# A ConvNeXt block and a windowed graph block on one core: the queue and the row chain reordered, the graph stage without loops on the four compute engines

**Profiler page.** How to read it: one execution, slowest core, us unless ns; L and a number is a source line. 1 busy time by engine, 2 the same in 40 slices (tenths; PEclk the granted TensorE clock), 3 DMA queues, 4 the chain that set the end, 5 groups by cost and what they waited for, 6 DMA issues and landing times.

```text
span 2187.2 us, 49786 instructions
## 1 busy us (share of the span) xinstructions
PE 1919.6 (88%) x16042; PEld 899.0 (41%) x16042; DVE 1521.0 (70%) x5840; ACT 1113.3 (51%) x2630; POOL 643.8 (29%) x407
## 2 busy tenths in 40 slices
PE   6998999999788898898888888888888888889886
PEld 2444555555333343343433333434343433434332
DVE  4222222222398889788888888888888888888897
ACT  0012444444465556565555555555555555656563
POOL 3002444444122322222222232222222222223232
PEclk9997999999799989899999999999999899989999
DMA  7872333333201111110111111111111111111010
GB/s 142 148 147 68 83 85 83 85 81 80 57 14 33 33 34 29 29 27 21 29 33 34 33 33 33 34 33 33 33 33 33 34 33 31 28 25 28 23 38 14
DMA packets 161305, 105.54 MB, mean 48 GB/s; under 512 B 120640, under 2 KB 158272, under 8 KB 160960
## 3 DMA queue, kind: packets, MB, share of 16 engines
q1 hardware_dynamic: 161088, 102.63, 20.5%
HBM read 54.40 MB, written 28.90 MB: 38 GB/s over the span
## 4 chain that ended last, share of the span: by engine, by line
PE 45%; issue 25%; ACT 12%; DVE 9%; POOL 6%; SPq 1%; DMA 1%; POOLq 0%; DVEq 0%; ACTq 0%
PE bank L867 7%; PE bank L1063 6%; PE bank L918 6%; PE bank L995 5%; ACT xam L494 4%; DVE red L783 4%; PE bank L926 4%; PE bank L892 3%; POOL hq L369 3%; POOL rn L361 2%; PE bank L1034 2%; ACT pb L510 2%; PE bank L1018 2%; PE bank L901 2%; DVE onehot L770 2%
## 5 line engine op out<-in xcount | busy, mean ns | idle before, releaser
L783 DVE TENSOR_REDUCE red<-bank 128x64 f32<-128x512 f32 x1176 | 751.6, 679 | 221.1 <-PE bank L1063 202.7
L510 ACT CAST pb<-bank 64x192 bf16<-64x192 f32 x1176 | 367.6, 313 | 391.7 <-PE bank L1034 361.5
L1063 PE MATMUL bank<-onehot,pb 128*32 128x512 bf16 x7056 | 517.3, 401 | 4.6 <-DVE red L783 4.0
L369 POOL TENSOR_TENSOR hq<-red,arena 128x384 f32<-128x384 f32 x196 | 201.8, 1029 | 548.5 <-DVE red L783 537.8
L350 POOL TENSOR_TENSOR rs<-ve,mhalf 112x16 f32<-112x16 f32 x56 | 162.4, 2899 | 351.6 <-DVE ve L689 351.6
L770 DVE TENSOR_SCALAR onehot<-slot 128x256 bf16<-128x256 bf16 x1568 | 244.2, 227 | 0.0
L1004 PE MATMUL bank<-arena,wqs 128*128 128x448 f32 x336 | 174.9, 605 | 55.3 <-DMA arena<-yb 51.6
L1063 PEld LDWEIGHTS bank<-onehot,pb 128*32 128x32 bf16 x7056 | 137.3, 97 | 183.4 <-issue 84.6
L361 POOL TENSOR_TENSOR rn<-nv,mhalf 128x28 f32<-128x28 f32 x28 | 135.9, 4854 | 219.3 <-DVE nv L742 219.3
L867 PE MATMUL bank<-arena,toep 120*120 120x448 f32 x384 | 161.6, 582 | 21.4 <-DVE arena L621 21.4
L1034 PE MATMUL bank<-pb,nidentb 128*128 128x192 bf16 x784 | 139.0, 261 | 38.8 <-ACT pb L510 38.8
(11 more groups left out here) (92 smaller groups left out, 2570.0 us busy)
## 6 DMA issues: line engine op xcount, KB each, us to landing
arena<-yb SPq DMA_DIRECT2D x336, 56.0 KB, 2.0
arena<-in_x SPq DMA_DIRECT2D x24, 392.0 KB
ht<-conv_d SPq DMA_DIRECT2D x112, 84.0 KB
xt<-in_x SPq DMA_DIRECT2D x112, 84.0 KB
x_d<-x1o SPq DMA_DIRECT2D x112, 84.0 KB
ht<-x_d SPq DMA_DIRECT2D x112, 84.0 KB
xt<-x_d SPq DMA_DIRECT2D x56, 168.0 KB, 3.2
out<-x1o SPq DMA_DIRECT2D x112, 84.0 KB, 2.0
```

The source lines that it names most:

```text
L369: nc.gpsimd.tensor_tensor(hq[:, :, :, :], red[:, k, :, :, :], qs[:, b, :, wx, :].unsqueeze(1).broadcast_to([128, 2, T, NN]), ALU.add).then ...
L510: last = nc.scalar.copy(pb[64 * u:64 * u + 64, k, part, :, :, u, :], src[64 * u:64 * u + 64, :, :, :])
L783: nc.vector.tensor_reduce(red[:, k, h, t, :], src, axis=mybir.AxisListType.X, op=op).then_inc(s["red_done"], 1)
L1063: last = mm(bank[32 * q:32 * q + 32, (k + t) % 2, :], pb[:, k, part, g, c, :, :].rearrange("p u o -> p (u o)"), onehot[:, k, g, :, :].rear ...
```

**Starting point.**

| | us |
|---|---|
| median of 3 runs | 2190.81 (2185.35 to 2200.28) |
| the profiled execution, its own time | 2189.12 |
| its span, first to last instruction | 2187.2 |
| PE, DVE, ACT, POOL busy in the span | 1919.6, 1521.0, 1113.3, 643.8 |

**Computes.**

```python
def layer0(x):                                   # dim = 24
    h = depthwise_conv7x7(x, conv_w) + conv_b
    h = layernorm_over_channels(h) * ln_g + ln_b
    h = gelu(h @ w1 + b1)                        # 24 -> 96
    h = h @ w2 + b2                              # 96 -> 24
    return h * layer_scale + x

def layer1(x):                                   # windows of 8 x 8 = 64 nodes, K = 9
    y = (conv1x1(x, fc1_w) + fc1_b) * fc1_s + fc1_t
    nodes = windows(y)                           # (32 * 49, 64, 24)
    xn = nodes / norm(nodes)
    idx = top_k(-(|xn|^2 - 2 xn xn^T + |xn|^2), 9)
    x_j = nodes[idx]
    feat = concat(nodes, x_j - nodes)
    h = max_over_k(gelu((feat @ ew.T + eb) * es + et))     # 48 channels
    return (conv1x1(windows_back(h), fc2_w) + fc2_b) * fc2_s + fc2_t + x
```

**Change tried.** The layout of `x1_d` becomes 128 partitions, so that a store or a load of x1 is one DMA. `load_y2` has eight DMAs in place of twelve, two of them with group 3's rows written three times from one source. In SP's queue `load_y2` stands ahead of `load_iter`, which is moved two iterations further ahead; `load_res` has four DMAs. Of the four copies into xam, ACT keeps two, and POOL makes the others as a multiplication of its own (rnt by yb), each behind the one-hots of its slot. The row chains move: `norm` and DVE's `norms` earlier in slot 0, all of `turn_norm` and both `take_norm` in slot 1, `square_xa` later in slot 2, `halfsq` earlier in slot 3; node terms 0 to 4 stand in slots 0 to 2 rather than 1 to 4; `fc2` gp 1 is spread over slots 4 and 5. The loops of PE, ACT, DVE and POOL in the graph stage become Python loops, so their code is written out; SP keeps its loop.

```diff
-        x1_d = nc.dram_tensor("x1_d", (NI, G, 2 * C, L), F32, kind="Internal").ap()
+        x1_d = nc.dram_tensor("x1_d", (NI, 128, 2, L), F32, kind="Internal").ap()
...
             def store_x1(i, b):
                 sp.wait_ge(x1_dn, 2 * (i + 1))
-                for g in range(G):
-                    sp.dma_start(x1_d[i, g, :, :].rearrange("(u c) l -> c u l", u=2),
-                                 x1o[32 * g:32 * g + C, 2 * b:2 * b + 2, :]).then_inc(x1_out[b], 16)
+                sp.dma_start(x1_d[i, :, :, :], x1o[:, 2 * b:2 * b + 2, :]).then_inc(x1_out[b], 16)
...
             def load_iter(i, b):
...
+                sp.dma_start(x1t[:, b, :, :], x1_d[i, :, :, :]).then_inc(x1t_in[b], 16)
...
             def load_res(i, b):
                 at_least(sp, s["fin_done"], 2 * (i - 1))
+                rows = x1_d[i, :, :, :].rearrange("(gp h c) u l -> h u c gp l", gp=2, h=2)
                 for h in range(2):
-                    sp.dma_start(x1r[64 * h:64 * h + 2 * C, b, :, :],
-                                 x1_d[i, h:G:2, :, :].rearrange("g p l -> p g l")).then_inc(x1r_in[b], 16)
+                    for u in range(2):
+                        sp.dma_start(x1r[64 * h + C * u:64 * h + C * (u + 1), b, :, :], rows[h, u, 0:C, :, :]
+                                     ).then_inc(x1r_in[b], 16)
...
-        QS_AT = (((), ()), ((0,), (1,)), ((2,), (3,)), ((), ()), ((), (4,)), ((), ()), ((), (5,)))
+        QS_AT = (((), (0,)), ((1,), (2,)), ((3,), (4,)), ((), ()), ((), ()), ((), ()), ((), (5,)))
...
             def load_y2(i, b):
                 sp.wait_ge(s["y_done"], 2 * (i + 1))
-                for t in range(T):
-                    for blk in range(4):
-                        g, u = (t, 3)[blk // 2], blk % 2
-                        sp.dma_start(y2[32 * blk:32 * blk + 32, b, t, :, :], yb[32 * g:32 * g + 32, b, u, :, :]
+                for u in range(2):
+                    for t in range(T):
+                        sp.dma_start(y2[32 * u:32 * u + 32, b, t, :, :], yb[32 * t:32 * t + 32, b, u, :, :]
                                      ).then_inc(y2_in[b], 16)
+                    sp.dma_start(y2[64 + 32 * u:96 + 32 * u, b, :, :, :].rearrange("c t w i -> c t (w i)"),
+                                 yb[96:128, b, u, :, :].rearrange("c w i -> c (w i)").unsqueeze(1).broadcast_to([32, T, L])
+                                 ).then_inc(y2_in[b], 16)
...
-            with sp.Fori(0, NI // 2 - 2) as j:
+            load_iter(3, 1)
+            load_y2(2, 0)
+            load_iter(4, 0)
+            with sp.Fori(0, NI // 2 - 3) as j:
                 for b in range(2):
-                    load_iter(2 * j + (b + 3), 1 - b)
-                    load_y2(2 * j + (b + 2), b)
+                    load_y2(2 * j + (b + 3), 1 - b)
+                    load_iter(2 * j + (b + 5), 1 - b)
                     store_iter(2 * j + b, b)
                     load_res(2 * j + (b + 2), b)
...
@@ the gpsimd block
+            def spread_xa(i, b, g):
+                pool.wait_ge(s["xa_done"], 2 * (i + 1))
+                at_least(pool, s["dist_mm"], WX * (i - 1))
+                nc.gpsimd.tensor_tensor(xam[32 * g:32 * g + 32, b, :, :, g, :], rnt[32 * g:32 * g + 32, :, :, :],
+                                        yb[32 * g:32 * g + 32, b, :, :, :].rearrange("p u w i -> p w u i"), ALU.mult
+                                        ).then_inc(s["xam_pool"], 1)
+                pool.wait_ge(s["xam_pool"], 2 * i + (g - 1))
...
@@ pool_slot, behind scale_y(i + 1, ..., 1)
+                if ahead1 and pre and wx in (2, 3):
+                    pool.wait_ge(s["onehot_done"], n + 2)
+                    if wx == 3:
+                        pool.wait_ge(s["addq_done"], n)
+                    spread_xa(i + 1, (b + 1) % 2, wx)
...
-            with pool.Fori(1, NI // 2 - 1) as j:
+            for j in range(1, NI // 2 - 1):
...
@@ act_slot, behind the copy to slot
+                if pre and wx == 2:
+                    square_xa(i + 1, (b + 1) % 2)
                 if pre and wx in (2, 3):
-                    for g in (2 * wx - 4, 2 * wx - 3):
-                        spread_xa(i + 1, (b + 1) % 2, g)
+                    spread_xa(i + 1, (b + 1) % 2, wx - 2)
                 if pre and wx == 1:
-                    take_norm(i + 1, 0)
+                    for h in range(2):
+                        take_norm(i + 1, h)
...
-            with act.Fori(1, NI // 2 - 2) as j:
+            for j in range(1, NI // 2 - 2):
...
@@ dve_slot
+                if pre and wx == 0:
+                    norms(i + 1)
                 if pre and wx == 1:
                     spread_norm(i + 1)
                 if gather:
                     reduce(n, r % 2, 1)
...
-                if pre and wx == 0:
-                    norms(i + 1)
                 if gather:
                     reduce(n, r % 2, 2, top8s=G * (n + 4) if ahead3 else 0)
...
-            with dve.Fori(1, NI // 2 - 1) as j:
+            for j in range(1, NI // 2 - 1):
...
@@ pe_slot
-                if pre and wx == 2:
-                    turn_norm(i + 1, (4,))
+                if pre and wx == 0:
+                    norm(i + 1)
                 if pre and wx == 3:
                     halfsq(i + 1, bn, 0, 0)
                 if ahead3:
                     dist(n + 3, i + (wx + 3) // WX, r3 // WX, r3 % WX)
                 if gath:
                     gather(n, k, 1)
                 if ahead1:
                     subtract(n + 1, 1 - k, 0, s["hi_done"], s["res1_mm"])
-                if pre and wx == 0:
-                    norm(i + 1)
-                if pre and wx == 2:
-                    turn_norm(i + 1, (5, 6))
                 if pre and wx == 3:
                     halfsq(i + 1, bn, 0, 1)
+                    halfsq(i + 1, bn, 1, 0)
                 if post and wx == 4:
                     fc2(i - 1, bn, 0)
+                if post and wx == 5:
+                    fc2(i - 1, bn, 1, (1,))
...
                 if ahead2:
                     ranks(n + 2)
                 if pre and wx == 1:
-                    turn_norm(i + 1, (0, 1, 2, 3))
+                    turn_norm(i + 1, range(WX))
                 if pre and wx == 3:
-                    halfsq(i + 1, bn, 1, 0)
+                    halfsq(i + 1, bn, 1, 1)
+                if post and wx == 4:
+                    fc2(i - 1, bn, 1, (0,))
                 if post and wx == 5:
-                    fc2(i - 1, bn, 1)
+                    fc2(i - 1, bn, 1, (2,))
                 if early and wx == 5:
                     fc1(i + 2, b, j + 1, 0)
                 for e in qb:
                     node_terms(i + 1, bn, j + b, e)
-                if pre and wx == 3:
-                    halfsq(i + 1, bn, 1, 1)
...
-            with pe.Fori(1, NI // 2 - 1) as j:
+            for j in range(1, NI // 2 - 1):
...
```

More of the change, by code:

```diff
@@ L300, in _ @@
             for b in range(2):
-                sp.wait_ge(x1_out[b], 16 * G * (NI // 2 - 1))
+                sp.wait_ge(x1_out[b], 16 * (NI // 2 - 1))
                 sp.wait_ge(ctr_d, NSTEP - 2 + 2 * b)
@@ L310, in _ @@
             for b in range(2):
-                sp.wait_ge(x1_out[b], 16 * G * (NI // 2))
-            with sp.Fori(0, NI // 2 - 2) as j:
+                sp.wait_ge(x1_out[b], 16 * (NI // 2))
+            load_iter(3, 1)
+            load_y2(2, 0)
+            load_iter(4, 0)
+            with sp.Fori(0, NI // 2 - 3) as j:
                 for b in range(2):
-                    load_iter(2 * j + (b + 3), 1 - b)
-                    load_y2(2 * j + (b + 2), b)
+                    load_y2(2 * j + (b + 3), 1 - b)
+                    load_iter(2 * j + (b + 5), 1 - b)
                     store_iter(2 * j + b, b)
                     load_res(2 * j + (b + 2), b)
+            load_y2(NI - 3, 1)
             load_iter(NI - 1, 1)
+            store_iter(NI - 6, 0)
+            load_res(NI - 4, 0)
+            load_y2(NI - 2, 0)
+            store_iter(NI - 5, 1)
+            load_res(NI - 3, 1)
+            load_y2(NI - 1, 1)
             for b in range(2):
-                load_y2(NI - 2 + b, b)
                 store_iter(NI - 4 + b, b)
@@ L406, in _ @@
                 scale_y(0, 0, k)
+            for g in (2, 3):
+                spread_xa(0, 0, g)
             for n in range(3 * WX):
                 pool_slot(n, n // WX, (n - WX) // (2 * WX), n % (2 * WX), add=n > 0, post=n >= WX)
-            with pool.Fori(1, NI // 2 - 1) as j:
+            for j in range(1, NI // 2 - 1):
                 for r in range(WX, 3 * WX):
@@ L587, in _ @@
                 take_xb(0, 0, u)
-            for g in range(G):
+            for g in range(2):
                 spread_xa(0, 0, g)
@@ L707, in residual @@
                 dve.wait_ge(x_in[r % NBUF // 2], 16 * G * (old + 1))
-                at_least(dve, x1_out[r % NBUF // 2], 16 * G * old)
+                at_least(dve, x1_out[r % NBUF // 2], 16 * old)
```

(14 more changed lines are left out.)

9 lines of the change are left out of this document (2 added, 7 removed).

**Estimate beforehand.** Loop iterations of 57.86 us were DVE's 48, some 4 waiting for PE, and 5.56 of branch and y2 stalls. Steady iterations: 52.3 + 0.75 - 2.5 + 0.15 = 50.7; total 2189 - 177 = 2012 us, forecast's own range 1980 to 2042.

**Effect.** Faster: a run takes 7.0% less time than it did.

The changed kernel takes 2038.99 us in the median (2036.98 to 2041.6, four runs), the kernel before 2191.1 beside it: a ratio of 0.930 (95% interval 0.927 to 0.934). The profiled execution took 2036.98 us (span 2035.2).

The account below looks back on a forecast made before the run.

Parts of the forecast that it names:

- Loops and queue: PE's back edges and y2's wait in SP's queue go; each of 24 loop iterations falls to 52.3 us, 133 us in all.
- y2 just in time: y2's eight DMAs land 7.1 us after make_y, node term 0 ready at 7.4; upper end 9.7, a wait of 2.3.
- Rival 2: Node term 0 waits 2.3 us for y2 each iteration, 1 us more from a lowered clock; 2085 us named, chance 0.12.
- Slot 0: Norm moved to the front and node term 0 at the slot's end cost +0.75 us an iteration, bounds 0 to 2.05.
- Slots 3 to 5: PE's lateness for DVE shrinks as copies and matmuls move: -2.5 us an iteration, bounds 0 and -3.44.
- POOL and DVE: POOL's operations holding DVE change by +0.15 us an iteration; the two new multiplications, 2.12 us each, cost zero.
- The sum: A steady iteration of 50.7 us saves 172 over 24; iterations 0, 1 and 26 together 3, the start 1.7: 2012 us.
- What would show it: Signs: graph-stage clock 1.00, no PE branch of microseconds, y2 wait under 0.5 us; wrong if iterations stay over 52 us.
- rival 5: Straight code arrives too late, each fetched block holding PE 3.71 us: 65.5 us an iteration, 2410 us; chance 0.03.
- rival 3: POOL's two new multiplications hold DVE, 4.2 us an iteration: 2125 us; chance 0.05.
- rival 1: Only the stalls go, the order inside slots gives nothing: 52.3 us an iteration, 2054 us; chance 0.14.
- Rival 4: DVE alone is left, its waits for PE vanish in all slots: 48.1 us an iteration, 1944 us; chance 0.08.

Follow-up runs that it names:

- e8: Kernel before with loops of PE, ACT, DVE and POOL written out and SP's queue as changed, order inside slots kept: 2054.35 us, ratio 0.937.
- e2: Kernel before with only the loops of PE, ACT, DVE and POOL written out: 2182.38 us, ratio 0.997.
- e3: Kernel before with only SP's queue as changed (y2's eight DMAs at the head, load_iter two iterations further ahead), loops kept: 2110.69 us, ratio 0.965.
- e1: Changed kernel with norm and norms of slot 0 back at their old places: 2031.69 us, ratio 0.928.
- e9: Changed kernel with ACT's square of y moved right behind make_y of u = 1, norm kept at the head of slot 0: 1991.99 us, ratio 0.907.
- e12: Changed kernel with ACT's square right behind make_y of u = 1 and y2's first four DMAs issued after make_y of u = 0: 1995.99 us, ratio 0.911.
- e7: Changed kernel with the three fc2 matmuls of gp 1 together again in slot 5: 2095.48 us, ratio 0.955.
- e4: Changed kernel with all four copies into xam on ACT again and none on POOL: 2076.55 us, ratio 0.948.
- e6: Changed kernel with norm and norms at old places, hq later in slots 1 and 2, y2's first four DMAs sooner: 1948.77 us, ratio 0.889.

**Why the prediction was right, and where it was off.**

- **Loops and queue, 133 us: right.** e8 measures 2191.7 - 2054.4 = 137, every iteration at the straight 52.27. The text listed the two stalls as parts of the 5.56 us; e2 and e3 show that they cover one another and that only their sum can be read off.
- **y2 just in time: right in size, and hidden.** Three copies issue in 0.64 (0.7 taken), all eight in 5.1 us (5.2), landing at 7.2 (7.1) in 11 of 26 iterations and up to 1.5 later in the rest. In the changed kernel PE comes to the term 8.6 to 10 us behind `make_y` where the clock has fallen; in the four iterations without a fall it comes at 7.5 to 7.6, and in two of these it waits. Rival 2 was true in kind and covered by the falls: with PE in time (e1, e9) it waits 0.8 us for y2 on the mean, and e12 against e9 prices it at 8.41 - 6.92 = 1.5 us an iteration with the falls, where the rival had 3.3.
- **Slot 0: the step that failed.** The forecast had +0.75 with an upper bound of 2.05; measured is 9.49 - 6.74 = +2.75. In iterations 3 and 15, without a fall, slot 0 takes 7.65, +0.91: the displaced matmuls were sized nearly right, and even the two iterations that wait for y2 as well (+1.5 and +1.75) stay within the bound. What was left out is the clock. The step let `norm` start "when ACT's square ends", a wait of 0.6 us by its own rows (0.65 measured), and priced the lateness of `dist`, but not what a wait with narrow matmuls behind it does to the granted clock, though the earlier trace rows showed 0.50 behind a branch. Rival 2 had the clock in its price; the step for slot 0 did not.
- **Slots 3 to 5: right, a little small.** 24.36 became 21.22 us, -3.1 for -2.5. Slot 5 is e7's edit, 8.49 to 6.78; slot 4's 0.2 for the matmul that moved in is 7.33 - 7.13. The copies moved to POOL are worth 1.7 us an iteration as a whole (53.16 - 51.46, e4), more than the 0.8 credited to slot 4: with all four on ACT in the new order `dist` waits 1.7 us for xb, where it waited 1.1 before.
- **POOL and DVE: right in kind.** rne fell to 0.51 (0.5 said). Slot 2's one-hots are held by 1.6 us, near the 1.65 worked out for them and mx together, but in 11 of 24 iterations only, and mx not at all (0.36 us); in the others POOL gives way. Slot 1's hold of mx did not come. Slots 1 and 2 together: 14.64 to 14.22, -0.4 for +0.15.
- **The sum.** 24 x (51.46 - 50.7) = 18 us; iterations 0, 1 and 26 gave -2 instead of 3, 5 more, with a fall in slot 0 of each; the start gained 1.0 instead of 1.7; the end is 0.5 longer. That is 24 of the 25 us between 2012 and the profiled 2037. That the time stayed within the range was in part luck: slot 0 came out 2.0 us an iteration worse than forecast, beyond its own bound, and slots 1 to 5 made up 1.2 of it.
- **Said wrongly in "What would show it":** the granted clock is not 1.00 through the graph stage, and iterations stay near 51.5, between the forecast and the 52 named as refuting it. The eleven waits of PE without a named releaser that the kernel before had, 32.1 us in all, have no counterpart in the changed one: rival 5 is out. e4 puts out rival 3, and rival 1 is what e8 built. Rival 4, DVE alone at 48.1 us an iteration, did not come, but e6 comes near it with 48.28. One slip of addition: the upper end of y2's landing, 9.7, is 9.9 by its own terms, which decides nothing.

What stays open: why iterations 3, 6, 15 and 21, with the same wait and the same narrow matmuls, keep the full clock, how a change in another slot alters that, and why in slot 2 0.13 us in hq's start go with another engine giving way. Not tried: spreading `norm` over two slots, and e12 with the later hq of e6.

**What to carry to other kernels.**

Price a stall by the kernel that is left when it is gone: two stalls that cover one another can give much less singly than together (9 and 80 us here, 137 both). When a group of narrow matmuls moves to where its engine waits, count the granted clock behind it, not only the wait; here the falls behind 0.65 us of wait cost slot 0 some 1.8 us on the mean (9.49 against 7.65). And where two engines are held at a shared resource, a wait that puts the less urgent one behind can be nearly free: hq behind the one-hots saved 1.6 us in slot 2 for 0.2 in slot 3 where DVE had been held, and is part of the fastest version.
